# Order of products and quarter groups in a linear-attention and expert layer on one core

### What does this kernel compute?

```python
xn = _layernorm(x)
# branch 1: attention
h = _rmsnorm(_layernorm(xn, ln1_g, ln1_b), rms_in_w)
q, k, v = (silu(causal_conv4(h @ W)) for W in (Wq, Wk, Wv)); q, k = l2norm(q) * Kd ** -0.5, l2norm(k)
g = -exp(A_log) * softplus(h @ Wa + dt_bias); beta = sigmoid(h @ Wb)
for t in range(256):                       # state S: 4 heads x 32 x 64
    S = S * exp(g[t])
    delta = (v[t] - k[t] @ S) * beta[t]
    S = S + outer(k[t], delta);  o[t] = q[t] @ S
a = xn + (_rmsnorm(o, o_norm_w) * silu(h @ Wg)) @ Wo
a = gelu(_layernorm(a, ln2_g, ln2_b) @ W2 + b2) + a
# branch 2: 2 shared and 16 routed experts of width 64, top 4 by a softmax router
f = shared_experts(xn) + sum(gate[e] * (gelu(xn @ up[e].T) @ down[e].T) for e in top4)
out = x + a + f
```

### What was edited?

On TensorE, `merge` and `merge_last` go in four parts where they went in two, with other products between the parts; in slot 4, two of the four `pairs` groups go behind the chunk's last products. The tail's products (`turn_h2`, `project_w2`, `turn_out`) go behind `chunk_last`, and `down(r, 15)` from the round's end to between two corner quarters. The streams of VectorE and ScalarE are put in an order that answers to it: `add_ffn(p, 1)` goes ahead of the preparation in slot 5, `output` behind the chunk, the zeroing of the state to the end of the round before, and the product of step 15 ahead of `turn_inverse`. The products themselves are the same ones.

```diff
 # ScalarE: turned, gelu2 from early() to behind o_copy, o_squares
+                    if p and c == 1:
+                        turned(p - 1)
+                    if p and c == 2:
+                        gelu2(p - 1)
 # VectorE: early / late
                 if c == 4:
-                    pairs(g)
+                    pairs(g, (0, 1))
...
                 if c == 4:
+                    pairs(g, (2, 3))
                     turn_pairs(g)
 # VectorE: round_
-                if p is not None:
-                    dve.memset(state[:], 0.0).then_inc(s_ready.sem, 1)
...
+                    if p is not None and c == 5:
+                        add_ffn(p, 1)
                     if g is not None:
                         early(p, g, after, c, link_a)
                     if p is not None and c == 1:
                         add_ffn(p, 0)
-                    if p and c == 5:
-                        output(p - 1)
...
                     if c != 3:
                         product(r, 2 * c)
-                    if p is not None and c == 5:
-                        add_ffn(p, 1)
+                    if p and c == 5:
+                        output(p - 1)
...
+                product(r, 15)
                 if g is not None:
                     turn_inverse(g)
                     convolve(g, 3, link_a)
-                product(r, 15)
...
                     to_columns(g)
+                    dve.memset(state[:], 0.0).then_inc(s_ready.sem, 1)
 # TensorE: merge, merge_last (the same edit in both)
-                for c in range(part * NCH // 2, (part + 1) * NCH // 2):
+                for c in range(part * NCH // 4, (part + 1) * NCH // 4):
 # TensorE: round_, in a slot
+                    if c >= 6:
+                        down(r, 2 * c - 2)
+                    if p is not None:
+                        chunk_last(p, c)
+                    if g is not None and c == 4:
+                        pairs(g, (2,))
                     if p and c == 1:
                         turn_h2(p - 1)
                     if p and c == 2:
                         project_w2(p - 1)
                     if p and c == 5:
                         turn_out(p - 1)
-                    if c >= 6:
-                        down(r, 2 * c - 2)
-                    if p is not None:
-                        chunk_last(p, c)
                     if c == 1:
                         down(r, -1)
                     if c < 6:
                         down(r, 2 * c - 2)
                     if g is not None and c == 3:
                         sums_of(g, "fromstart", C_HEAD)
+                    if g is not None and c == 4:
+                        pairs(g, (3,))
 # TensorE: round_, behind the slots
-                up(r, 16); merge(g, 0); up(r, 17); merge(g, 1); down(r, 14)
-                rms(after); merge_last(g, 0); merge_last(g, 1)
-                out_gates(g, 0); project_out(p); out_gates(g, 1); down(r, 15)
+                up(r, 16); merge(g, 0); up(r, 17); merge(g, 1)
+                down(r, 14); merge(g, 2); down(r, 15); merge(g, 3)
+                rms(after)
+                merge_last(g, 0); out_gates(g, 0, 0)
+                merge_last(g, 1); out_gates(g, 0, 1)
+                merge_last(g, 2); project_out(p, 0)
+                merge_last(g, 3); project_out(p, 1)
+                out_gates(g, 1, 0); out_gates(g, 1, 1)
```

More of the change, by code:

```diff
@@ L728, in early @@
                         project(g, 1)
-                    if p:
-                        turned(p - 1)
                 if c == 2:
@@ L736, in early @@
                                 .then_inc(emptied(g, "brow", hf), 1)
-                    if p:
-                        gelu2(p - 1)
                 if c == 3 and g is not None:
@@ L1100, in keys_in_columns, with pairs @@
                 dve.transpose(kcol, chunks(conv[:, 1, :])).then_inc(kcol_ready.sem, 1)
-            def pairs(g):
+            def pairs(g, quarters):
                 dve.wait_ge(mask_ready.sem, mask_ready.at(g, 2))
-                for q in range(4):
+                for q in quarters:
                     dve.wait_ge(*full_of(g, "pairs", q))
@@ L1409, in merge @@
                 hold()
-                for c in range(part * NCH // 2, (part + 1) * NCH // 2):
+                for c in range(part * NCH // 4, (part + 1) * NCH // 4):
                     ins = heads(c, bank_at[("mergeX", g)][0], HB, lambda r: at_turned[r, c, :],
                                 lambda r: ttb0[r, c, HB:C], True, True)
-                if part:
+                if part == 3:
                     ins.then_inc(filled(g, "mergeX"), 1)
@@ L1457, in down, with out_gates @@
                     ins.then_inc(down_done.sem, 1)
-            def out_gates(g, b2):
-                for hf in range(2):
-                    one(g, ("ogate", b2, hf), wproj[:, W_G + b2 * P:W_G + (b2 + 1) * P], half(hn, hf))
+            def out_gates(g, b2, hf):
+                one(g, ("ogate", b2, hf), wproj[:, W_G + b2 * P:W_G + (b2 + 1) * P], half(hn, hf))
             def chunk_first(p, c):
@@ L1507, in chunk_last, with project_out @@
                 ins.then_inc(o_full.sem, 1)
-            def project_out(p):
+            def project_out(p, hf):
                 pe.wait_ge(og_ready.sem, og_ready.at(p, NC_SEQ))
[L1511 to L1518, removed]
+                pe.wait_ge(*room(p, "enc", hf))
+                for n in range(4):
+                    t = 4 * hf + n
+                    for v2 in range(2):
+                        ins = pe.matmul(bank(p, "enc", hf)[:, n * P:(n + 1) * P], og[:, v2, t * P:(t + 1) * P],
+                                        wo[:, v2, :], start=(v2 == 0), stop=(v2 == 1))
+                ins.then_inc(filled(p, "enc", hf), 1)
             def turn_h2(p):
@@ L1567, in round_ @@
                     features(after)
-                up(r, 16)
-                if g is not None:
+                if g is None:
+                    up(r, 16)
+                    up(r, 17)
+                    down(r, 14)
+                    down(r, 15)
+                    project_out(p, 0)
+                    project_out(p, 1)
+                else:
+                    up(r, 16)
                     merge(g, 0)
-                up(r, 17)
-                if g is not None:
+                    up(r, 17)
                     merge(g, 1)
[L1574 to L1577, removed]
+                    down(r, 14)
+                    merge(g, 2)
+                    down(r, 15)
+                    merge(g, 3)
+                    if after is not None:
+                        rms(after)
                     merge_last(g, 0)
+                    out_gates(g, 0, 0)
                     merge_last(g, 1)
[L1580 to L1585, removed]
+                    out_gates(g, 0, 1)
+                    merge_last(g, 2)
+                    if p is not None:
+                        project_out(p, 0)
+                    merge_last(g, 3)
+                    if p is not None:
+                        project_out(p, 1)
+                    out_gates(g, 1, 0)
+                    out_gates(g, 1, 1)
                 if g is None:
```

### Where does the old version spend its time?

One profiled execution on the slowest core, in us unless ns is written; L12 is line 12 of the kernel. 1 busy time (PEld: TensorE's weight loads), 2 busy tenths in 40 slices (PEclk: granted clock), 3 DMA queues, 4 the chain that ended last, 5 costly groups with the idle time before them and its releaser, 6 DMA issues.

```text
span 1086.0 us, 43021 instructions
## 1 busy us (share of the span) xinstructions
PE 906.9 (84%) x19112; PEld 646.2 (60%) x19424; DVE 734.0 (68%) x1827; ACT 606.1 (56%) x1071; POOL 288.2 (27%) x380
## 2 busy tenths in 40 slices
PE   1686999878979899879989789788997999889864
PEld 1344666656666676656666466665666666656653
DVE  1567386866778577866778567784777876686451
ACT  3564574556835586464835468254873668333422
POOL 1030014412334212422243123331233422132241
PEclk9788799979999899979998699997999989996996
DMA  3025111430044111440034200441113401341100
GB/s 99 20 75 124 42 41 50 106 88 18 28 118 101 40 38 30 135 101 11 32 83 110 69 22 24 118 99 41 32 34 99 120 12 32 82 118 42 42 23 19
DMA packets 116936, 68.37 MB, mean 63 GB/s; under 512 B 71952, under 2 KB 97808, under 8 KB 116752
## 3 DMA queue, kind: packets, MB, share of 16 engines
q1 hardware_dynamic: 116752, 65.62, 22.6%
HBM read 52.49 MB, written 13.11 MB: 60 GB/s over the span
## 4 chain that ended last, share of the span: by engine, by line
PE 67%; DVE 12%; ACT 9%; issue 8%; DMA 1%; POOL 1%; SPq 0%; DVEq 0%; ACTq 0%; POOLq 0%
PE ps L1307 27%; PE ps L1326 21%; PE ps L1455 11%; DVE conv L935 3%; PE ps L1516 3%; PE ps L1313 2%; ACT raw L831 2%; ACT hid L804 2%; DVE hid L1147 2%; ACT L804 2%; PE ps L1359 1%; PE ps L1354 1%; DVE hn L1066 1%; DVE raw L1217 1%; DVE raw L1218 1%
## 5 line engine op out<-in xcount | busy, mean ns | idle before, releaser
L1455 PEld LDWEIGHTS ps<-wdown,hid 128*128 128x128 f32 x1152 | 160.8, 209 | 76.6 <-issue 61.2
L1455 PE MATMUL ps<-wdown,hid 128*128 128x128 f32 x1152 | 173.1, 299 | 29.4 <-DVE xres L1155 20.8
L1307 PE MATMUL ps<-xnT,wup 128*128 128x512 f32 x288 | 166.5, 662 | 0.0
L552 POOL TENSOR_TENSOR og<-og,ogate 128x128 f32<-128x128 f32 x128 | 80.6, 650 | 184.2 <-DVE og L1178 172.3
L935 DVE SCALAR_TENSOR_TENSOR conv<-raw,vecs,conv 128x1024 f32<-128x1024 f32 x96 | 123.5, 1286 | 3.3 <-ACT conv L648 1.0
L817 ACT ACTIVATE delta<-ps 128x256 f32<-128x256 f32 x64 | 24.3, 380 | 174.3 <-PE ps L1326 174.1
L522 POOL TENSOR_TENSOR omr<-oms,small 128x4 f32<-128x4 f32 x64 | 21.6, 337 | 369.3 <-DVE oms L1171 369.3
L1307 PE MATMUL ps<-hn,wproj 128*128 128x512 f32 x192 | 113.0, 720 | 3.2 <-DVE hn L1066 3.2
L804 ACT ACTIVATE hid<-ps 128x512 f32<-128x512 f32 x144 | 81.0, 597 | 42.6 <-PE ps L1307 42.2
L1147 DVE TENSOR_TENSOR hid<-hid,gates 128x512 f32<-128x512 f32 x128 | 90.0, 711 | 7.9 <-ACT hid L804 7.6
L523 POOL TENSOR_TENSOR orr<-omr,small 128x4 f32<-128x4 f32 x64 | 74.1, 1158 | 5.0
(11 more groups left out here) (152 smaller groups left out, 1897.1 us busy)
## 6 DMA issues: line engine op xcount, KB each, us to landing
gates<-scratch_gate_dram SPq DMA_DIRECT2D x256, 128.0 KB, 3.0
xin<-in_x_dram SPq DMA_DIRECT2D x8, 512.0 KB, 4.4
scratch_a_dram<-raw SPq DMA_DIRECT2D x8, 512.0 KB, 3.9
rl<-scratch_a_dram SPq DMA_DIRECT2D x32, 128.0 KB, 3.4
scratch_t_dram<-raw SPq DMA_DIRECT2D x8, 512.0 KB, 3.3
rl<-scratch_t_dram SPq DMA_DIRECT2D x32, 128.0 KB, 3.7
xres<-in_x_dram SPq DMA_DIRECT2D x8, 512.0 KB, 4.8
out_dram<-xres SPq DMA_DIRECT2D x8, 512.0 KB, 3.9
```

Of the source, the lines that this page charges most:

```text
L552: ins = pool.tensor_tensor(bchunk(og, v2, c), bchunk(og, v2, c), bchunk(ogate, v2, c), ALU.mult)
L1307: pe.matmul(bank(g, *job), lhs, rhs, start=True, stop=True).then_inc(filled(g, *job), 1)
L1455: ins = pe.matmul(ps[:, BANK_Y, t * P:(t + 1) * P], h[:, t * P:(t + 1) * P], wdown[:, m, :], start=(m == 0 and t == 0), stop=(m == BLKS - ...
```

### How fast was the old version?

| | before |
|---|---|
| median of 3 runs | 1087.69 us (1086.55 to 1091.21) |
| profiled execution, its own time | 1087.77 us |
| its span in the profile | 1086.0 us |
| TensorE matmul busy | 906.9 us, 84%, 19112 instructions |
| TensorE weight load busy | 646.2 us, 60%, 19424 instructions |
| VectorE busy | 734.0 us, 68% |
| ScalarE busy | 606.1 us, 56% |
| GpSimd busy | 288.2 us, 27% |
| mean granted TensorE clock | 0.911 |
| chain of waits that ended last | PE 67%, DVE 12%, ACT 9%, issue 8% |

### What was expected?

TensorE was taken to bound the kernel where the change acts. Stalls 27, experts' sum 18, early zeroing 5 and clock 9 us made 59 us; less 14 us given back, about 45 us net: 1043 us, range 1012 to 1073.

### Did it help?

Run time went down by 3.9%.

The change makes the kernel 3.9% faster: 1047.09 us (1037.80 to 1053.13, 4 runs) against 1089.11 us (1086.55 to 1091.21, 4 runs), a ratio of 0.9608 with a 95% interval of 0.9527 to 0.9689. The profiled execution took 1043.82 us.

What follows compares the result with a forecast made beforehand.

Steps and rivals of the forecast that it cites:

- Stalls of small products: TensorE's "issue" waits before small products, 54.4 us: long products between quarters let fetching catch up; half gained, 27 us.
- The clock: Gate products behind the corners keep full clock, with as much again: 27 us over 7 rounds, one third counted, 9 us.
- The experts' sum: The sum of the second half of the experts is freed earlier, which takes 18 of 20.8 us of TensorE's waits.
- The early zeroing: Zeroing the state earlier takes 5 of 6.8 us of TensorE's waits.
- The give-back: 14 us returned: ScalarE and VectorE sit closely behind TensorE in the closing part, and the wait for the inverse grows.
- The way to slower: Spread small products hold the clock at 0.50 longer, 27 us; waits on interleaved banks cancel gains: about 1105 us; slower 0.06.

### Why was the prediction right, and where its sum was not?

The change was forecast at 1043 us, 1012 to 1073, and took 1047.09 us against 1089.11 us. The total came out; its terms did not come from where they were put, and that the sum came so close is in part luck.

**The main cause.** Most of the 42 us comes from the order outside the closing part (what each engine does first in a chunk's slot, and when the state is zeroed), not from the corner products: with these left in halves and the closing order as before, and all else changed, the kernel took 1053.06 us, 0.9726 of before (0.9649 to 0.9803). Building up from the kernel before, the ratios are 0.9894 with the second experts' sum first in slot 5 (11.5 us of 1089), 0.9849 with the state zeroed early as well (4.9 us), 0.9806 with the tail's products behind the chunk's (4.7 us), 0.9726 with the pair products split (8.7 us), and 0.9608 with the closing part (12.8 us). Each step is the difference of two ratios with intervals of 0.5 to 0.8% to either side, so the second to fourth could each be nothing and the last is at the edge; the first, and the sum of the first four, stand clear of their intervals. Read backwards, from the changed kernel, taking the early zeroing back costs 1.6% and the split of the pairs 1.3%, with about 1.1% to either side. So some parts need each other: the closing part made alone on the kernel before was slower, 1095.27 us for 1086.86 and a ratio of 1.0153 (1.0095 to 1.0211), and the pair split alone gained 0.4%, a ratio of 0.9959 (0.9922 to 0.9997).

**Stalls of small products, 27 us forecast.** The forecast took half of TensorE's waits before small products as gained, 27 us, because long products stand between the quarters. The size of the wait was right: "issue" before the small products fell from 54.4 to 26.5 us. The worth was not. With each corner product in one run, and all else of the change kept, "issue" was 43.6 us, 17.1 us more, and the kernel took 1045.86 us, a ratio of 0.9651 for the change's 0.9608, which is no difference clear of their intervals. The step that failed is to count an idle gap of TensorE as time of the kernel, in a stretch where another engine is as close. Behind the last corner product VectorE needs 4.57 us until the state is zeroed. With the corners in one run, TensorE has 9.1 us of gates and output projections left behind it (72.7 us in 8 rounds) and VectorE waits for TensorE. With quarters, half of those products stand between the corners, the last corner product comes 5.2 us ahead of the next chunk (41.3 us in 8 rounds), and TensorE waits 1.16 us for VectorE. In the profiled executions the quarters still shortened the round's end, from a round's last output product to the next chunk, by 12.1 us in 7 rounds; the waits for `resid` and `delta` of the recurrence took 6.2 us of it back, and 6.7 us were lost ahead of the first and behind the last chain round, which stays unexplained. In the pairs the small products stand ahead of the recurrence's own product. With the pairs whole that product ended 7.9 us after they began, with the split 3.9 us, and the kernel was 1.3% slower, 1061.83 us (0.9740 of before).

**The clock, 9 us forecast.** The forecast counted a third of two gate pairs a round, in doubt whether quarters hold the clock. They do, in the main: in one closing stretch the granted clock was 1.00 where it had been 0.70 before, and over the same products of 7 round ends 44.4 us were at the lower level, against 78.5 us with the corners in one run. At half the rate 34.1 us would be an estimate of 17 us, and with the stalls these stretches got 12.1 us shorter, the kernel not measurably. So the doubt was the wrong one. Elsewhere the clock did cost: with the closing part alone on the kernel before TensorE waited up to 3.49 us at the round's start, products behind that wait ran at half the clock (2.08 us for 1.12 us), and the slots grew by 12.9 us.

**The experts' sum, 18 us forecast.** This term was mis-sized. The wait of 20.8 us went altogether, but that order alone, on the kernel before, gained 1.06%, 11.5 us (1074.51 us for 1086.86): the waits for `resid` and `delta` of the recurrence rose by 16.7 us in its place.

**The early zeroing, 5 us forecast from a wait of 6.8 us.** With slot 5's order and the early zeroing on the kernel before the wait was gone, and the two ratios put the gain at 4.9 us, within their noise. So the term fits the move by itself. In the change the wait is there again, 7.2 us, since the quarters bring TensorE to the next chunk earlier, and the move is worth more than its term. The step that failed is to take the wait as it stood before for the price of the move within the change. What the move does is to take two steps of VectorE, `residual` and `new_hn`, 2.4 us together, from ahead of the next chunk. That could not be priced from the wait of before, since there 2.8 us of TensorE's own work (the last gates and `down(r, 15)`) stood behind `project_out` and hid most of it. With the whole change but the zeroing left where it was, the wait was 22.0 us and the kernel 1066.28 us, 0.9770 of before, 1.6% behind the change.

**Left out of the sum.** The tail's products behind the chunk's (about 4.7 us) and the earlier end of the recurrence's product in slot 4 (about 8.7 us with the split) had no term. Both sizes lie within noise; they stand where the corner stalls fell short.

**The give-back, 14 us forecast.** VectorE close behind TensorE was the right reason, and it shows in TensorE's 7.2 us of waits for the zeroing; the wait for the inverse, the forecast's other reason, didn't grow much: TensorE stood 6.2 us ahead of the eight first corner products before and 6.8 us after (VectorE's wait for the inverse's transfer fell from 6.7 to 1.1 us in the whole run).

**The way to slower** was that quarters keep the clock low for longer. They did the opposite. Its price doesn't add up either: 27 us above 1088 with the gains cancelled is 1115 us, not 1105. A way to slower exists in this change, but another one: its closing part without its zeroing, on the kernel before.

### What carries over to other kernels?

When several engines run one fixed order each and sit close to each other, a gap of the busiest engine is worth its length only if what the engine does next is what the others wait for; ask of each stretch what work is left on each engine behind the last shared result. Small products that stand ahead of a recurrence's own product delay the whole chain, so put the recurrence first and the rest behind it; taking that back here cost 1.3%, taking back the filled gaps of the closing part nothing that could be measured. When a product is moved away from a hand-over that it used to hide, look at what then stands there, and move that in the same change: the closing part alone cost 0.8% in the medians and 1.5% in the ratio, and gained about 1.2% with the rest, which is as much as the noise of that comparison.

### What did the runs show of the hardware?

A run of 256 corner products with their weight loads stalls near its end, with nothing in the trace to wait for: 3.59 us before, 2.38 us with one run for each corner product in another order, and 0.53 us at most in the round shown with quarters and long products between (3.1 us the longest of its whole run). The page counts 151 instruction transfers in 2.47 MB, 16 KB each, before and after; TensorE's 38,536 matmuls and weight loads before make 150.5 blocks of 256. In the trace one such transfer began 1.0 us into the 3.59 us stall and ended 1.5 us before its end, and each of the five stalls of over 3 us near the end of the last corner product, in the kernel before, shows the same: a transfer was on its way in the stall and ended 1.3 to 1.5 us before it. That the stream of instructions ran dry fits this; no run tested it by itself. The Trainium skill, page "Runtime: NRT & Kernel Launch", section "Instruction fetch mechanics", says that the stream is refilled in blocks of 16 KiB, 256 instructions, and that the cost is mostly hidden. The size agrees with the 16 KB here; if that reading is right, the cost is not hidden in these runs of small products.

The lower clock stood with small products and stalls and behind idle time: before, a closing stretch had 0.70 on the mean, and with the closing part alone on the kernel before it was 0.50 in the 5 us behind a wait of 3.49 us, so that idle time at one place was paid again in the long products behind it (2.08 us for 1.12 us). Repeated runs of the kernel before on one core spread from 1069.18 to 1101.54 us in the first set of experiments, 3%, more than any single part of this change is worth.
